# Expert outputs of a mixture-of-experts block: one accumulated table in DRAM, or two tables with plain writes

## The chip, the cores and the metric

The kernel runs on one core of a Trainium2 chip. The metric is device time in microseconds (us) from start to end of one execution; lower is better. TensorE does the matmuls, VectorE and ScalarE the elementwise work, GpSimd (POOL) the indirect DMAs and a few small operations, and SyncE (SP) issues the plain DMAs. All DMAs run on the core's 16 DMA engines.

## The reference

2048 tokens of 128 numbers (8 sequences of 256), three sublayers, each added to the stream `x`:

```python
x = x + 0.5 * ffn(layernorm(x), ...)
x = x + attn(layernorm(x), Wq, Wk, Wv, Wo)
x = x + 0.5 * ffn(layernorm(x), ...)
```

The two ffn sublayers have the same weights. Each is a shared feed-forward net of 1024 hidden units over all tokens, plus 8 experts of 512 hidden units. A router picks the best two experts for each token, and an expert takes its first 320 tokens:

```python
topk_p, topk_i = jax.lax.top_k(probs, 2)
rw = topk_p / jnp.sum(topk_p, axis=-1, keepdims=True)
dispatch = order[:, :capacity]                      # [8, 320] token numbers
xg = xf[dispatch]
eout = (silu(xg @ rg) * (xg @ ru)) @ rd             # per expert
contrib = eout * (w * valid)[..., None]
routed = zeros_like(xf).at[dispatch.reshape(-1)].add(contrib.reshape(-1, h))
return silu(x @ sg) * (x @ su) @ sd + routed
```

So a token gets at most two contributions, one of its first choice and one of its second. The attention has 16 heads of width 8, and its softmax is over that width.

## The kernel before

The stream `X` stays in SBUF, 16 tiles of 128 tokens, taken in 4 chunks (`c`) of 512 tokens. The hidden units are cut into slots of 128: for a slot TensorE does the gate and up products (`gate_up`, L427 to L429), ScalarE the silu (L616), VectorE the product into `Hd` (`hidden`, L709), and TensorE two slots later the down product (`down`, L449 shared, L452 expert). A shared unit (one chunk) has 8 slots, an expert has 4 with 320 columns. There are 64 slots per layer. In layer 0 the order is shared chunks 0 and 1, half of chunk 2, the 8 experts, the other half of chunk 2, chunk 3; in layer 1 shared chunks 0 to 2, the 8 experts, chunk 3.

Everything else is put between the slots by tables written out by hand (`TENSOR_STAGES`, `SCALAR_STAGES`, `VECTOR_STAGES`, by half slots, and `POOL_STAGES`, a plain list). Each engine runs its own list in order, and semaphores join them; an operation that waits holds all behind it on its engine.

How tokens reach an expert and come back:

- GpSimd scatters the normalised rows of each tile into `rows_dram[l]`, at the place that the expert's list gives them (`dispatch`, L983), once for the first choice and once for the second: 64 indirect DMAs. A row has 132 numbers: 128 of the token, its id (`COL_ID`), its first expert (`COL_E0`) and two weights. Places that no token takes hold `init_row`, with an id behind the last token.
- SP loads an expert's 320 rows into `xg` (L372, L376), a ring of six. It waits first until the scatter of six experts ago has landed.
- After the expert's matmuls TensorE turns the output (`out_turn`, L509), and VectorE writes it, times the weight `wsl`, into `yw` (L841), a ring of two; it waits until the scatter of two experts ago has landed. The weights come from three small operations (L822 to L824, in `gathered`).
- GpSimd adds `yw` into the table `sums_dram[l]` by three indirect DMAs with `compute_op=ALU.add` (128, 128 and 64 rows of 512 bytes; `add_outputs`, L997). Since two experts may hold the same token, the expert before must have landed:

```python
if g:
    pool.wait_ge(added, 16 * NB * g)
```

- SP has zeroed the table before (`init_sums`, L336, L338), for layer 0 in the loading stage, for layer 1 after it has issued the loads of layer 0's last expert. When all 8 experts have landed it reads the table back, 256 KB for each chunk, into `sums`, a ring of two (L386); the third read waits for the first add.
- VectorE adds it into `X` (`add_sums`, L847): `combine(c)` in layer 0 at half slots 116, 120, 120 and 122, `finish(c)` in layer 1 at half slots 251, 253, 255 and 258. The last slot is 127, at half slot 254. Behind `combine(c)` follow the attention's statistics (`a_stats`), GpSimd's power (`attn_pow`), the normalised rows on ScalarE (`a_apply`, L594) and TensorE's `a_turn` (L516) and `a_gram`. Behind the last `finish` follow the last shared output (`out_add`, L830) and the store of `out`.

Of the kernel before, what the change touches and what calls it, by code (L numbers as in the profile page):

```python
# [13 lines left out]
P = 128  # L14
# [71 lines left out]
def macaron_block_kernel(nc, x, w_gate_up, w_down, w_attn, w_router, consts, out):  # L86
# [36 lines left out]
    FAR = 4096  # L123
    LN_EPS = 1e-5
# [5 lines left out]
    RAW_RING, XG_RING, H_RING, XA_RING = 4, 6, 3, 3  # L130
# [42 lines left out]
    with ExitStack() as ctx:  # L173
# [11 lines left out]
        sums_dram = [nc.dram_tensor(f"sums_{l}", [T + P, H], F32, kind="Internal").ap() for l in range(LAYERS)]  # L185
# [31 lines left out]
        xgT_lo = sb("xgT_lo", [P, 2, CAP], F32R)  # L217
        wsl = sb("wsl", [P, XG_RING, NB])
        yw = sb("yw", [P, 2, NB, H])
        sums = sb("sums", [P, 2, TPC, H])  # L220
# [71 lines left out]
        added = sem("added")  # L292
# [17 lines left out]
        def gidx(l, e):  # L310
            return l * E + e

# [6 lines left out]
        def _(sp):  # L319
# [14 lines left out]
            def init_sums(l):  # L334
                for c in range(CHUNKS):
                    sp.dma_start(sums_dram[l][c * C:(c + 1) * C, :].rearrange("(p t) h -> p (t h)", p=P), zeros[:])\  # L336
                        .then_inc(sums_init[l], 16)
                sp.dma_start(sums_dram[l][T:T + P, :], zeros[:, 0:H]).then_inc(sums_init[l], 16)  # L338
# [22 lines left out]
            for l in range(LAYERS):  # L361
                for e in range(E):
                    g = gidx(l, e)
                    if l == 0 and 2 <= e <= 4:
                        for p in range(PIECES - 10 + 2 * e, PIECES - 8 + 2 * e):
                            piece(p)
                    if e == 0:
                        sp.wait_ge(dispatched[l], 16 * TOP * TILES)
                    if g >= XG_RING:
                        sp.wait_ge(added, 16 * NB * (g - XG_RING + 1))  # L370
                    full = CAP // P
                    sp.dma_start(xg[:, g % XG_RING, 0:full, :],  # L372
                                 rows_dram[l][e * CAP:e * CAP + full * P, :].rearrange("(j p) c -> p j c", p=P))\
                        .then_inc(rows_in[g % XG_RING], 16)
                    for r0, n in BLOCKS[full:]:
                        sp.dma_start(xg[0:n, g % XG_RING, full, :],  # L376
                                     rows_dram[l][e * CAP + r0:e * CAP + r0 + n, :]).then_inc(rows_in[g % XG_RING], 16)
                if l == 0:
                    init_rows(1)
                    init_sums(1)  # L380
                sp.wait_ge(added, 16 * NB * E * (l + 1))
                for c in range(CHUNKS):
                    k = l * CHUNKS + c
                    if k >= 2:
                        sp.wait_ge(combined, k - 1)
                    sp.dma_start(sums[:, k % 2, :, :],  # L386
                                 sums_dram[l][c * C:(c + 1) * C, :].rearrange("(t p) h -> p t h", p=P))\
                        .then_inc(sums_in[k % 2], 16)
# [299 lines left out]
        def _(dve):  # L688
# [125 lines left out]
            def gathered(le):  # L814
                l, e = le
                g = gidx(l, e)
                r = g % XG_RING
                dve.wait_ge(xg_hi_done, g + 1)
                dve.tensor_tensor(xgT_lo[:, g % 2, :], psM[0][:, 0:CAP], xgT_hi[:, g % 2, :].bitcast(F32), ALU.subtract)\
                    .then_inc(xg_lo_done, 1)  # L820

                then(dve.tensor_scalar(wsl[:, r, :], xg[:, r, :, COL_E0], float(e), None, ALU.is_equal))  # L822
                then(dve.tensor_tensor(wsl[:, r, :], wsl[:, r, :], xg[:, r, :, COL_DW], ALU.mult))
                then(dve.tensor_tensor(wsl[:, r, :], wsl[:, r, :], xg[:, r, :, COL_W1], ALU.add))  # L824
# [9 lines left out]
            def out_turn(u):  # L834
# [3 lines left out]
                if g >= 2:  # L838
                    dve.wait_ge(added, 16 * NB * (g - 1))
                for j, (r0, n) in enumerate(BLOCKS):  # L840
                    ins = dve.tensor_scalar(yw[0:n, g % 2, j, :], psM[1][0:n, j * P:(j + 1) * P],  # L841
# [3 lines left out]
            def add_sums(k, c):  # L845
                dve.wait_ge(sums_in[k % 2], 16 * (k // 2 + 1))
                ins = dve.tensor_tensor(X[:, tiles_of(c), :], X[:, tiles_of(c), :], sums[:, k % 2], ALU.add)  # L847
# [85 lines left out]
        def _(pool):  # L933
            steps = [0]

            def then(ins):
# [7 lines left out]
            pool.iota(init_row[:, COL_ID:COL_ID + 1].bitcast(U32), pattern=[[0, 1]], base=T, channel_multiplier=1)\  # L944
                .then_inc(pool_const, 1)

            then(pool.iota(XN[:, :, COL_ID].bitcast(U32), pattern=[[P, TILES]], base=0, channel_multiplier=1))
# [41 lines left out]
            def add_outputs(l, e):  # L989
                g = gidx(l, e)  # L990
                pool.wait_ge(out_read, unit_of[(EXPERT, l, e)] + 1)
                if e == 0:
                    pool.wait_ge(sums_init[l], 16 * (CHUNKS + 1))
                if g:
                    pool.wait_ge(added, 16 * NB * g)
                for j, (r0, n) in enumerate(BLOCKS):
                    pool.indirect_dma_start(  # L997
                        out=sums_dram[l],
                        out_offset=bass.IndirectOffsetOnAxis(ap=xg[0:n, g % XG_RING, j, COL_ID:COL_ID + 1].bitcast(U32), axis=0),
                        in_=yw[0:n, g % 2, j, :], in_offset=None, compute_op=ALU.add,  # L1000
                    ).then_inc(added, 16)
# [47 lines left out]
```

## Time and profile before

| | |
|---|---|
| median of 3 runs | 337.44 us (336.42 to 339.32) |
| span of the profiled execution, first to last instruction | 334.6 us |
| own time of the profiled execution outside its span | not listed; the median of the runs is 2.84 us above the span |
| mean granted TensorE clock | 0.960 |
| TensorE busy | 295.4 us (88%) |
| VectorE busy | 188.3 us (56%) |
| GpSimd busy | 164.1 us (49%) |
| ScalarE busy | 125.2 us (37%) |
| moved by DMA | 25.84 MB, mean 77 GB/s |

Busy shares are means over stages with different limits, and pipelined matmuls count as busy for longer than the engine needs them. The page's chain of work that ended last is followed back from the last instruction, at each step to what released it. The waits list who stood for whom. A timeline row has start, duration, engine, line, operation, tensors and, in brackets, the idle time of the engine before it with what ended that idle time.

### The profile page before, as it was taken

The numbers are of one execution on the slowest core, as the hardware profiler recorded it, in microseconds if no ns is written. First come the engines' busy times: TensorE is split into PE (matmuls) and PEld (weight loads), VectorE is DVE, ScalarE is ACT, GpSimd is POOL, SyncE is SP. The second block draws the span as 40 slices with busy tenths as digits, with TensorE's granted clock in tenths as the row PEclk, the third lists the DMA queues.
The fourth block names the chain that finished last, engine by engine and source line by source line (L and its number), as shares of the span: only waits on it lengthen the run. The fifth ranks groups of instructions, "written<-read, shape, count | busy, mean of one in ns | idle before, by whom it ended". The sixth has DMA issues, their size and how long they took to land.

```text
span 334.6 us, 5361 instructions
## 1 busy us (share of the span) xinstructions
PE 295.4 (88%) x1774; PEld 256.7 (77%) x1774; DVE 188.3 (56%) x686; ACT 125.2 (37%) x282; POOL 164.1 (49%) x157
## 2 busy tenths in 40 slices
PE   0599979999999999909977999979999999999944
PEld 0489768888888888808856989859889888888844
DVE  3998565368745644227667678635434556554414
ACT  2374335246434333205642444342232443433210
POOL 5558787600653666613121767781700465556620
PEclk9999979999999999987996999999999999999995
DMA  8939425147339223231000101100031133222246
GB/s 222 300 91 342 178 69 150 46 109 201 37 54 303 22 22 29 21 87 50 2 1 0 34 32 35 55 13 1 0 84 41 10 47 42 24 20 20 24 81 188
DMA packets 32235, 25.84 MB, mean 77 GB/s; under 512 B 3601, under 2 KB 27592, under 8 KB 32080
## 3 DMA queue, kind: packets, MB, share of 16 engines
q1 hardware_dynamic: 23984, 19.96, 20.9%
q0 software_dynamic: 7936, 5.34, 11.7%
q10 hardware_dynamic: 288, 0.20, 0.4%
q8 instruction: 14, 0.23, 0.3%
q14 instruction: 13, 0.11, 0.1%
HBM read 14.18 MB, written 12.93 MB: 81 GB/s over the span
## 4 chain that ended last, share of the span: by engine, by line
PE 34%; POOL 23%; DMA 20%; issue 13%; DVE 6%; ACT 2%; POOLq 1%; SPq 0%; DVEq 0%
DMA sums<-yw,xg 15%; POOL sums L997 15%; PE psD L449 8%; POOL rows L983 7%; PE psG L427 3%; PE psG L428 3%; PE psG L429 3%; PE psU L429 3%; PE psU L427 3%; DMA sums<-sums 3%; PE psU L428 3%; PE psM L475 2%; PE psD L452 1%; DMA X<-x 1%; PE psM L527 1%
## 5 line engine op out<-in xcount | busy, mean ns | idle before, releaser
L709 DVE TENSOR_TENSOR Hd<-S,psU 128x512 f32<-128x512 f32 (+1 forms) x128 | 74.7, 584 | 81.7 <-ACT S L616 74.9
L616 ACT ACTIVATE S<-psG 128x512 f32<-128x512 f32 (+1 forms) x128 | 66.1, 516 | 129.2 <-PE psU L429 128.9
L997 POOL DMA_INDIRECT sums<-yw,xg x48 | 72.9, 1519 | 83.9 <-DVE yw L841 39.2
L983 POOL DMA_INDIRECT rows<-XN,place_u x64 | 64.2, 1002 | 30.5 <-issue 17.2
L449 PE MATMUL psD<-wd,Hd 128*128 128x128 f32 x512 | 71.5, 285 | 4.8 <-DVE Hd L709 4.8
L449 PEld LDWEIGHTS psD<-wd,Hd 128*128 128x128 f32 x512 | 69.0, 201 | 8.6 <-DVE Hd L709 5.0
L452 PE MATMUL psD<-Hd,wd 128*128 128x320 f32 x128 | 44.8, 432 | 0.0
L427 PE MATMUL psG<-xT_hi,wgu_hi 128*128 128x512 f32 x64 | 32.7, 511 | 8.5 <-DVE Hd L709 8.5
L427 PE MATMUL psG<-xgT_hi,wgu_hi 128*128 128x320 f32 x64 | 32.1, 502 | 0.0
L957 POOL TENSOR_TENSOR rstd<-var_eps,mhalf 128x4 f32<-128x4 f32 x12 | 13.0, 1081 | 37.5 <-DVE var_eps L730 37.4
L429 PE MATMUL psG<-xT_hi,wgu_lo 128*128 128x512 f32 x64 | 26.2, 409 | 0.0
L428 PE MATMUL psG<-xT_lo,wgu_hi 128*128 128x512 f32 x64 | 26.1, 408 | 0.0
L427 PE MATMUL psU<-xT_hi,wgu_hi 128*128 128x512 f32 x64 | 26.1, 407 | 0.0
L429 PE MATMUL psU<-xT_hi,wgu_lo 128*128 128x512 f32 x64 | 26.0, 407 | 0.0
L428 PE MATMUL psU<-xT_lo,wgu_hi 128*128 128x512 f32 x64 | 25.9, 404 | 0.0
L594 ACT ACTIVATE XN<-X,shift,rstd 128x128 f32<-128x128 f32 x44 | 18.1, 485 | 16.4 <-POOL shift L958 16.3
L841 DVE TENSOR_SCALAR yw<-psM,wsl 128x128 f32<-128x128 f32 (+1 forms) x48 | 13.7, 341 | 14.2 <-PE psM L509 9.7
L452 PEld LDWEIGHTS psD<-Hd,wd 128*128 128x128 f32 x128 | 21.1, 189 | 0.3
L427 PEld LDWEIGHTS psG<-xT_hi,wgu_hi 128*128 128x128 f32 x64 | 12.6, 197 | 9.7 <-DVE Hd L709 9.2
L429 PE MATMUL psU<-xgT_hi,wgu_lo 128*128 128x320 f32 x64 | 19.8, 309 | 0.0
L428 PE MATMUL psU<-xgT_lo,wgu_hi 128*128 128x320 f32 x64 | 19.8, 309 | 0.0
L429 PE MATMUL psG<-xgT_hi,wgu_lo 128*128 128x320 f32 x64 | 19.8, 309 | 0.0
(123 smaller groups left out, 469.3 us busy)
## 6 DMA issues: line engine op xcount, KB each, us to landing
raw<-w_gate_up SPq DMA_DIRECT2D x20, 256.0 KB, 3.1
rows<-init_row SPq DMA_DIRECT2D x2, 1320.0 KB, 10.2
xg<-rows SPq DMA_DIRECT2D x16, 132.0 KB, 2.4
wd<-w_down SPq DMA_DIRECT2D x1, 2048.0 KB, 9.9
sums<-zeros SPq DMA_DIRECT2D x8, 256.0 KB, 5.1
sums<-sums SPq DMA_DIRECT2D x8, 256.0 KB, 3.0
X<-x SPq DMA_DIRECT2D x4, 256.0 KB, 4.8
rows<-XN,place_u POOLq DMA_INDIRECT x64, 2.3
```

Source lines behind the costliest of these rows:

```text
L427: pe.matmul(ps[:, 0:N], wgu_hi[:, o:o + P], hi, start=True, stop=False)
L428: pe.matmul(ps[:, 0:N], wgu_hi[:, o:o + P], lo, start=False, stop=False)
L429: mm = pe.matmul(ps[:, 0:N], wgu_lo[:, o:o + P], hi, start=False, stop=True)
L449: mm = pe.matmul(psD[u % 2][:, tokens], Hd[:, n % H_RING, tokens], wd[:, ht * P:(ht + 1) * P], start=(k == 0 and t == 0), stop=(k == tiles ...
L452: mm = pe.matmul(psD[u % 2][:, 0:N], wd[:, ht * P:(ht + 1) * P], Hd[:, n % H_RING, 0:N], start=(k == 0), stop=(k == tiles - 1))
L594: ins = act.activation(XN[:, t, 0:H], X[:, t, :], ACT.Identity, bias=shift[:, k, t:t + 1], scale=rstd[:, k, t:t + 1])
L616: act.activation(S[:, n % 2, 0:N], psG[n % 2][:, 0:N], ACT.Silu).then_inc(silu_done, 1)
L709: dve.tensor_tensor(Hd[:, n % H_RING, 0:N], S[:, n % 2, 0:N], psU[n % 2][:, 0:N], ALU.mult)\
L841: ins = dve.tensor_scalar(yw[0:n, g % 2, j, :], psM[1][0:n, j * P:(j + 1) * P], wsl[0:n, g % XG_RING, j:j + 1], None, ALU.mult)
L957: then(pool.tensor_tensor(rstd[:, k, ts], var_eps[:, k, ts], mhalf[:], ALU.pow))
L983: pool.indirect_dma_start(out=rows_dram[l], out_offset=bass.IndirectOffsetOnAxis(ap=place_u[:, l, k, c * TPC + t:c * TPC + t + 1], axis=0) ...
L997: pool.indirect_dma_start(out=sums_dram[l], out_offset=bass.IndirectOffsetOnAxis(ap=xg[0:n, g % XG_RING, j, COL_ID:COL_ID + 1].bitcast(U32 ...
```

## The change

Each token's two contributions go to two tables of `TABLE = T + P` rows in one DRAM tensor: the first choice to rows from 0, the second to rows from `TABLE`. No row is written twice by a token, so the writes need no sum and no order, and the read-back takes both tables. `COL_ID` now holds a float, the token's number plus `TABLE`, and VectorE forms the row `home` = id - `TABLE` x (the expert is the token's first).

```diff
-    RAW_RING, XG_RING, H_RING, XA_RING = 4, 6, 3, 3
+    RAW_RING, XG_RING, YW_RING, H_RING, XA_RING = 4, 6, 3, 3, 3
...
+        def scatter_landed(eng, g):
+            eng.wait_ge(scattered[g % YW_RING], 16 * NB * (g // YW_RING + 1))
...
             def init_sums(l):
-                for c in range(CHUNKS):
-                    sp.dma_start(sums_dram[l][c * C:(c + 1) * C, :].rearrange("(p t) h -> p (t h)", p=P), zeros[:])\
-                        .then_inc(sums_init[l], 16)
-                sp.dma_start(sums_dram[l][T:T + P, :], zeros[:, 0:H]).then_inc(sums_init[l], 16)
+                for k in range(TOP):
+                    for c in range(CHUNKS):
+                        rows = sums_dram[l][k * TABLE + c * C:k * TABLE + (c + 1) * C, :]
+                        sp.dma_start(rows.rearrange("(p t) h -> p (t h)", p=P), zeros[:]).then_inc(sums_init[l], 16)
...
                     if g >= XG_RING:
-                        sp.wait_ge(added, 16 * NB * (g - XG_RING + 1))
+                        scatter_landed(sp, g - XG_RING)
...
-                sp.wait_ge(added, 16 * NB * E * (l + 1))
+                for e in range(E - YW_RING, E):
+                    scatter_landed(sp, gidx(l, e))
                 for c in range(CHUNKS):
                     k = l * CHUNKS + c
                     if k >= 2:
                         sp.wait_ge(combined, k - 1)
-                    sp.dma_start(sums[:, k % 2, :, :],
-                                 sums_dram[l][c * C:(c + 1) * C, :].rearrange("(t p) h -> p t h", p=P))\
-                        .then_inc(sums_in[k % 2], 16)
+                    for j in range(TOP):
+                        rows = sums_dram[l][j * TABLE + c * C:j * TABLE + (c + 1) * C, :]
+                        sp.dma_start(sums[:, k % 2, j], rows.rearrange("(t p) h -> p t h", p=P)).then_inc(sums_in[k % 2], 16)
...
-                then(dve.tensor_scalar(wsl[:, r, :], xg[:, r, :, COL_E0], float(e), None, ALU.is_equal))
-                then(dve.tensor_tensor(wsl[:, r, :], wsl[:, r, :], xg[:, r, :, COL_DW], ALU.mult))
+                then(dve.tensor_scalar(first[:], xg[:, r, :, COL_E0], float(e), None, ALU.is_equal))
+                dve.scalar_tensor_tensor(out=home[:, r, :], in0=first[:], scalar=-float(TABLE), in1=xg[:, r, :, COL_ID],
+                                         op0=ALU.mult, op1=ALU.add)
+                then(dve.tensor_tensor(wsl[:, r, :], first[:], xg[:, r, :, COL_DW], ALU.mult))
...
-                if g >= 2:
-                    dve.wait_ge(added, 16 * NB * (g - 1))
+                if g >= YW_RING:
+                    scatter_landed(dve, g - YW_RING)
...
             def add_sums(k, c):
-                dve.wait_ge(sums_in[k % 2], 16 * (k // 2 + 1))
-                ins = dve.tensor_tensor(X[:, tiles_of(c), :], X[:, tiles_of(c), :], sums[:, k % 2], ALU.add)
+                dve.wait_ge(sums_in[k % 2], 16 * TOP * (k // 2 + 1))
+                then(dve.tensor_tensor(X[:, tiles_of(c), :], X[:, tiles_of(c), :], sums[:, k % 2, 0], ALU.add))
+                ins = dve.tensor_tensor(X[:, tiles_of(c), :], X[:, tiles_of(c), :], sums[:, k % 2, 1], ALU.add)
                 ins.then_inc(combined, 1)
...
                 if e == 0:
-                    pool.wait_ge(sums_init[l], 16 * (CHUNKS + 1))
-                if g:
-                    pool.wait_ge(added, 16 * NB * g)
+                    pool.wait_ge(sums_init[l], 16 * TOP * CHUNKS)
                 for j, (r0, n) in enumerate(BLOCKS):
                     pool.indirect_dma_start(
                         out=sums_dram[l],
-                        out_offset=bass.IndirectOffsetOnAxis(ap=xg[0:n, g % XG_RING, j, COL_ID:COL_ID + 1].bitcast(U32), axis=0),
-                        in_=yw[0:n, g % 2, j, :], in_offset=None, compute_op=ALU.add,
-                    ).then_inc(added, 16)
+                        out_offset=bass.IndirectOffsetOnAxis(ap=home[0:n, g % XG_RING, j:j + 1], axis=0),
+                        in_=yw[0:n, g % YW_RING, j, :], in_offset=None,
+                    ).then_inc(scattered[g % YW_RING], 16)
```

`sums` grows to two chunks of two tables, and the two iotas of `COL_ID` (L944, L947) write floats.

## Rows read from the trace of the kernel before

**Rows 1.** The page's chain that ended last, shares of the span by line:
```profile
DMA sums<-yw,xg 15%; POOL sums L997 15%; PE psD L449 8%; POOL rows L983 7%; PE psG L427 3%; PE psG L428 3%; PE psG L429 3%; PE psU L429 3%; PE psU L427 3%; DMA sums<-sums 3%; PE psU L428 3%; PE psM L475 2%; PE psD L452 1%; DMA X<-x 1%; PE psM L527 1%
```

**Rows 2.** Waits of the whole span: us in total, times, longest:
```profile
POOL sums L997 <- DMA sums<-yw,xg: 34.9, 14, 4.9
DVE X L847 <- DMA sums<-sums: 18.6, 4, 9.5
```

**Rows 3.** Chain in order of time, end of layer 0: start, us, what:
```profile
130.86 1.56 POOL sums L997
...
138.41 1.56 POOL sums L997
...
142.13 2.93 DMA sums<-yw,xg
...
148.19 0.70 DVE X L847
```

**Rows 4.** Timeline of VectorE, layer 0's experts to the attention:
```profile
81.91 0.86 DVE L841 TENSOR_SCALAR yw<-psM,wsl 128x128 f32<-128x128 f32 x3 [0.79 <-PE psM L509]
...
91.01 0.17 DVE L824 TENSOR_TENSOR wsl<-wsl,xg 128x3 f32<-128x3 f32 x1
...
95.42 0.86 DVE L841 TENSOR_SCALAR yw<-psM,wsl 128x128 f32<-128x128 f32 x3 [0.79 <-PE psM L509]
...
122.76 0.86 DVE L841 TENSOR_SCALAR yw<-psM,wsl 128x128 f32<-128x128 f32 x3 [1.62 <-DMA sums<-yw,xg]
...
130.23 0.86 DVE L841 TENSOR_SCALAR yw<-psM,wsl 128x128 f32<-128x128 f32 x3 [1.23 <-DMA sums<-yw,xg]
...
137.98 0.68 DVE L830 SCALAR_TENSOR_TENSOR X<-psD,X 128x512 f32<-128x512 f32 x1
...
158.11 0.69 DVE L709 TENSOR_TENSOR Hd<-S,psU 128x512 f32<-128x512 f32 x1 [1.73 <-issue]
```

**Rows 5.** Timeline of TensorE, 124 to 155 us:
```profile
124.06 0.19 PEld L427 LDWEIGHTS psG<-xT_hi,wgu_hi 128*128 128x128 f32 x1 [0.72 <-DVE Hd L709]
...
150.43 0.79 PE L427 MATMUL psG<-xT_hi,wgu_hi 128*128 128x512 f32 x1 [8.30 <-DVE Hd L709]
...
154.50 0.60 PE L516 MATMUL psM<-cst,XN 128*128 128x128 f32 x4
```

**Rows 6.** Timeline of GpSimd, the last of layer 0's dispatch:
```profile
64.01 0.97 POOL L983 DMA_INDIRECT rows<-XN,place_u  x1 [0.30 <-issue]
```

**Rows 7.** Chain in order of time, the same scatter's landing:
```profile
64.01 2.12 DMA rows<-XN,place_u
```

**Rows 8.** The tile `sums`, GpSimd's instructions, duration in ns min/median/max:
```profile
L997 POOL DMA_INDIRECT sums<-yw,xg x48: 1413/1553/1782, 83.0 to 319.2; - x48
```

**Rows 9.** Chain in order of time, end of layer 1:
```profile
319.24 2.99 DMA sums<-yw,xg
...
322.25 3.05 DMA sums<-sums
...
331.15 0.69 DVE X L830
```

**Rows 10.** Busy time of one stretch, the first read-backs; last three: clock, DMA share, GB/s:
```profile
145.10:148.20 3.10, 0.00 (x0) 0.00 (x0) 0.01 (x1) 0.00 (x0) 0.00 (x0) 0.85 0.56 166
```

**Rows 11.** Timeline of ScalarE, rows for the attention of chunk 0:
```profile
152.38 1.65 ACT L594 ACTIVATE XN<-X,shift,rstd 128x128 f32<-128x128 f32 x4 [10.50 <-POOL shift L958]
```

**Rows 12.** Timeline of VectorE, end of layer 1:
```profile
309.75 0.86 DVE L841 TENSOR_SCALAR yw<-psM,wsl 128x128 f32<-128x128 f32 x3 [0.93 <-PE psM L509]
...
317.23 0.69 DVE L709 TENSOR_TENSOR Hd<-S,psU 128x512 f32<-128x512 f32 x1 [1.59 <-ACT S L616]
```

**Rows 13.** Timeline of SP's DMA issues, the zeroing of both layers:
```profile
24.74 2.42 SPq L336 DMA_DIRECT2D sums<-zeros  x4
...
47.93 6.92 SPq L323 DMA_DIRECT2D raw<-w_gate_up  x4
...
99.52 6.54 SPq L336 DMA_DIRECT2D sums<-zeros  x4
```

More of the change, by code:

```diff
@@ L123, in macaron_block_kernel @@
     FAR = 4096
+    TABLE = T + P
     LN_EPS = 1e-5
@@ L184, in macaron_block_kernel @@
         rows_dram = [nc.dram_tensor(f"rows_{l}", [E * CAP, ROW], F32, kind="Internal").ap() for l in range(LAYERS)]
-        sums_dram = [nc.dram_tensor(f"sums_{l}", [T + P, H], F32, kind="Internal").ap() for l in range(LAYERS)]
+        sums_dram = [nc.dram_tensor(f"sums_{l}", [TOP * TABLE, H], F32, kind="Internal").ap() for l in range(LAYERS)]
         cst = sb("cst", [P, 3 * P])
@@ L217, in macaron_block_kernel @@
         xgT_lo = sb("xgT_lo", [P, 2, CAP], F32R)
+        first = sb("first", [P, NB])
         wsl = sb("wsl", [P, XG_RING, NB])
-        yw = sb("yw", [P, 2, NB, H])
-        sums = sb("sums", [P, 2, TPC, H])
+        home = sb("home", [P, XG_RING, NB], U32)
+        yw = sb("yw", [P, YW_RING, NB, H])
+        sums = sb("sums", [P, 2, TOP, TPC, H])
         stat = sb("stat", [P, LAYERS + 1, TILES, 6])
@@ L291, in macaron_block_kernel @@
         xg_turned, xg_hi_done, xg_lo_done = sem("xg_turned"), sem("xg_hi_done"), sem("xg_lo_done")
-        added = sem("added")
+        scattered = [sem(f"scattered{i}") for i in range(YW_RING)]
         sums_in = [sem(f"sums_in{i}") for i in range(2)]
@@ L837, in out_turn @@
                 dve.wait_ge(out_turned, experts_before(u + 1))
-                if g >= 2:
-                    dve.wait_ge(added, 16 * NB * (g - 1))
+                if g >= YW_RING:
+                    scatter_landed(dve, g - YW_RING)
                 for j, (r0, n) in enumerate(BLOCKS):
-                    ins = dve.tensor_scalar(yw[0:n, g % 2, j, :], psM[1][0:n, j * P:(j + 1) * P],
+                    ins = dve.tensor_scalar(yw[0:n, g % YW_RING, j, :], psM[1][0:n, j * P:(j + 1) * P],
                                             wsl[0:n, g % XG_RING, j:j + 1], None, ALU.mult)
@@ L943, in _ @@
             then(pool.memset(quarter[:], 0.25))
-            pool.iota(init_row[:, COL_ID:COL_ID + 1].bitcast(U32), pattern=[[0, 1]], base=T, channel_multiplier=1)\
-                .then_inc(pool_const, 1)
-            then(pool.iota(XN[:, :, COL_ID].bitcast(U32), pattern=[[P, TILES]], base=0, channel_multiplier=1))
+            pool.iota(init_row[:, COL_ID:COL_ID + 1], pattern=[[0, 1]], base=T + TABLE, channel_multiplier=1,
+                      allow_small_or_imprecise_dtypes=True).then_inc(pool_const, 1)
+            then(pool.iota(XN[:, :, COL_ID], pattern=[[P, TILES]], base=TABLE, channel_multiplier=1,
+                           allow_small_or_imprecise_dtypes=True))
             then(pool.iota(iota_e[:], pattern=[[1, E]], base=0, channel_multiplier=0, allow_small_or_imprecise_dtypes=True))
```

## The prediction

> **What bounds the kernel now.** First the chain that ended last, by line [rows 1]: the landing of the accumulating scatter and GpSimd's own work on it (L997) hold 15% each, more than any TensorE line. Then the waits [rows 2]: GpSimd waits 34.9 us in all for its own scatter to land, at 14 of its 16 experts, and VectorE waits 18.6 us for the summed table to come back into SBUF. Then the chain in order of time around the end of layer 0 [rows 3]: two scatters 1.86 us apart, the third at 142.13 (two steps from 138.41), 2.93 us until it has landed, then the read-back, and only at 148.19 the add into X (`combine(0)`, L847). An expert therefore costs GpSimd about 7.45 us (start at 130.86, next start at 138.41), while TensorE needs about 6.75 us for one, as the yw writes of experts 0 and 2 show (81.91 and 95.42, which no scatter held up, [rows 4]). GpSimd falls behind, and the debt is paid where somebody needs the sums: at `combine(0)` and at `finish(0)`. Everywhere else the queue of scatters is off the path.
>
> What the debt costs at `combine(0)`: VectorE is through with its last job at 138.66 (137.98 + 0.68) and stands 9.5 us [rows 2, 4]; the hidden products wait behind the add in VectorE's order, so TensorE stands 8.30 us, until 150.43 [rows 5]. A smaller part comes before: the yw writes of experts 6 and 7 were released by old scatters, after 1.62 and 1.23 us of idle where a write released by its matmul has 0.79 or, beside shared slots, 0.93 [rows 4, 12]; so they came 0.8 and 0.3 us late. The first also held the product behind it, and TensorE's next weight load stood 0.72 us [rows 5]; I take 0.6 of it, so everything is 0.9 us late when expert 7 is written.
>
> **The chain between GpSimd's experts goes (the wait on `added`).** Each scatter now writes a row of its own, and GpSimd waits only for yw. What it costs then: the trace has no plain scatter of yw, but it has 64 plain scatters of XN rows of 528 bytes, 0.97 us each and 1.27 us apart (0.97 + 0.30 of issue), the last landing 2.12 us after its start [rows 6, 7]. The accumulating ones take 1.55 us, 1.86 apart, and land in 2.93 to 2.99 [rows 3, 8, 9]. I take the plain price: engine and operation are the same, the rows about as long, and only the sum is missing. An expert then costs GpSimd 3 x 1.27 = 3.8 us, well under TensorE's 6.75, so no debt builds up. The ends of the bound are 1.27 and 1.86 us apart, 2.12 and 2.99 us to landing.
>
> The Trainium skill, page "DMA: Bandwidth & Descriptors", section "Anatomy of one DMA — SWDGE (gpsimd) path", fits about 2.0 us plus bytes over 436 GB/s to any DMA from GpSimd and knows no surcharge for a sum. By it the landing would save nothing, where the rows differ by 0.86 us; the forecast would be 1.7 us later (0.86 at either end).
>
> **Layer 0, step by step.** Expert 7's yw is written at 130.23 + 0.86 - 0.9 = 130.2. Scatters start 0.3 later, at 130.5; the third at 133.05; landed at 135.2. SP reads back two tables per chunk. One read takes 3.05 us [rows 9]. Two reads in flight already move together: 166 GB/s over 3.1 us is 0.51 MB, both of them, by 148.2 [rows 10]. Now four are queued at once (1.05 MB), so I take 3.45 us for the first pair, with 3.05 and 4.25 as ends. The sums are there at 138.65; VectorE is free at 137.76. `combine(0)` moves from 148.19 to 138.65, by 9.5 us.
>
> **What is late next.** Each chunk has a second add: 8 times 0.73 us (0.70 in [rows 3] and the issue of one more). The first of these lies on the path: statistics, GpSimd's power, the normalised rows (152.38 + 1.65 = 154.03) and the attention transposes at 154.50 [rows 5, 11] follow each other. They come at 154.03 - 9.5 + 0.73 = 145.2, where TensorE, let go at 141.6 with one gate_up and one down at full clock (2.5 us) ahead of it, arrives about 144.2, so the move there is about 9.2 us. Of the other three adds, VectorE's idle 1.73 us before the product at 158.11 [rows 4] takes some: 4 x 0.73 - 1.73 = 1.2 us of lateness stay, and about half of it reaches TensorE through the next chunk's rows. Net 8.7 us; the ends are 9.5 (adds free) and 6.6 (all four in full). The matmuls after the present stall run at the lower clock (first one 0.79 us, [rows 5]); with the stall gone they don't, but since the chain through VectorE sets 145.2, I give that nothing.
>
> **The end of layer 1**, in the times of before, where the experts are not held up: yw of expert 7 is written at 309.75 + 0.86 = 310.6 [rows 12]; scatters 310.9, 312.2, 313.45; landed 315.6 instead of 322.25 [rows 9]. The pair of reads is there at 319.05; VectorE is free at 317.92 [rows 12]. Then VectorE in its order: two adds to 320.5; product to 321.15; two adds to 322.6; product to 323.3. The third pair is asked for at 320.5 (two buffers only) and is there at 323.75, the fourth at 322.6 + 3.25 = 325.85; adds to 327.3; last output add (L830, 0.69, [rows 9]) to 328.0; then the store, as long as now (334.6 - 331.84 = 2.76). The end is 330.75 instead of 334.6, so 3.85 us. The start of this tail gains 6.3 us; 2.5 are given back by second adds and pairs of reads, because there VectorE and SP take turns with nothing beside them.
>
> **Edits at no cost.** Zeroing: eight writes of 256 KB per layer for four and a small one. In layer 0 SP issues them at 24.7 and then waits anyway until 47.93; in layer 1 four took 6.54 us from 99.52 [rows 13], so eight end near 113, 22 us ahead of the read-back. They share the DMA with scatters and pieces of weights, whose waits have as much room. Without that cover the three more would cost about 5 us. `home`: one more VectorE operation of 0.17 us [rows 4] for each of 16 experts; VectorE stands 0.8 to 0.9 us before every yw write [rows 4, 12] and catches up within the expert, so nothing, and 16 x 0.17 = 2.7 us if that cover were gone. The iotas in another type, the third yw buffer and the finer semaphores: nothing. SP's loads of later experts come earlier.
>
> **Sum.** 8.7 + 3.85 = 12.5 us. The profiled span of 334.6 becomes 322.1. The median of the runs, 337.44, is 2.84 above the span; I keep that: 324.9, say 325.0.
>
> **Rivals.**
> (A) The scatter without a sum is as dear as with one (the rule above is half of this). Per end 2 x 0.59 + 0.86 = 2.04 us, twice: 329.1. For it: the 64-row scatter is hardly cheaper than the 128-row one (the least is 1.41, the median 1.55, [rows 8]), so the price is mostly fixed; against it: [rows 6].
> (B) The read-back and the adds are uncovered: pairs take 4.25 us (0.8 more in layer 0, twice 0.8 in the tail) and all four adds of layer 0 count (2.1 more): 4.5 us, 329.5. For it: VectorE is nearly full after 148 us. Against: the idle before 158.11.
> (C) Slower than before: GpSimd stays the pace, since a plain scatter with these indices takes much longer than XN's. The 24 scatters of a layer run back to back from 83.05 (0.28 after the first yw); `combine(0)` is then at 83.05 + 23P + 2.12 + 3.45. That equals 148.19 less 0.8 for the adds at P = 2.56 us. At P = 2.7 the first layer loses 3.4 us; the second, whose scatters now take 8 x 7.45 less the first 0.9 of issue = 58.7 us, takes 23 x 2.7 + 2.12 = 64.2 and gives back the 2.5 of above, so 8.0: about 349. It needs twice the pitch of any plain scatter in the trace.
> (D) Better than forecast: `combine(0)` at 137.8 (0.85), its adds free (0.8), pairs as quick as single reads (0.8): 322.5.
> (E) The change moves nothing, because `combine(0)` is held by something other than the scatter, such as SP still zeroing tables: 336. The 22 us of room speak against it.
>
> **How the numbers follow.** Forecast 0.57, A 0.14, B 0.12, C 0.03, D 0.09, E 0.05. About 1% is what a measurement can tell from no change here (the runs spread over 336.4 to 339.3). Faster by over 1% is all but C, E: 0.92; same 0.05; slower 0.03. The forecast with the uncertain half microseconds spans 322.5 to 328; with D, A and B the range is 321.5 to 331. A and B together would give 333.6 and lie outside.
>
> **What would show it.** GpSimd at L997's successor: mean near 1.0 us, pitch 1.27, no wait for its own scatter. No wait of yw for a scatter. VectorE's idle before the first `combine` about 1 us instead of 9.5, TensorE's 8.30 us stall all but gone, its clock whole there. The tail from the last scatter's landing to the end 15 to 16 us, against 12.4 now. Wrong would be: a scatter mean near 1.5, reads of over 4 us, or the 9.5 us coming back as TensorE idle between 145 and 175.

## The result, and the profile after

| | before | after |
|---|---|---|
| median of the runs | 338.34 us (336.42 to 339.32, 4 runs) | 327.87 us (326.77 to 329.16, 4 runs) |
| ratio | | 0.969 (95% interval 0.965 to 0.974) |
| profiled span | 334.6 us | 327.1 us |
| mean granted TensorE clock | 0.960 | 0.978 |

The change made the kernel 3.1% faster, 10.5 us by the medians. Measured twice more beside other kernels the ratio was 0.975 (0.971 to 0.980) and 0.971 (0.966 to 0.976), so 8.7 to 10.8 us by the medians. The forecast was 12.5 us and 325.0 us, with a range of 321.5 to 331. Each time is 1.8 to 1.9 us above the span of its own execution. The profiled execution of the kernel before was therefore the quickest of its four, and that of the changed kernel the second slowest of four; that is why the spans differ by 7.5 us only.

The page of the changed kernel, its chain by line and its groups of GpSimd scatters. It answers to [rows 1] and [rows 8]:

```profile
PE psD L459 10%; POOL rows L994 8%; PE psD L456 6%; PE psG L434 6%; PE psG L435 5%; PE psG L436 5%; PE psU L434 5%; PE psU L435 5%; PE psU L436 5%; DMA sums<-sums 3%; PE psM L509 2%; POOL sums L1006 2%; PE psM L516 2%; POOL rstd L968 1%; DVE stat L727 1%
...
L1006 POOL DMA_INDIRECT sums<-yw,home x48 | 45.3, 943 | 97.5 <-DVE yw L850 87.8
L994 POOL DMA_INDIRECT rows<-XN,place_u x64 | 64.1, 1002 | 31.5 <-issue 16.9
```

The scatter with its landing, 30% of the chain before, has 2% left, and TensorE leads. A scatter of yw takes 0.94 us on the mean against 1.52. The idle time before it has another releaser, too: 87.8 of the 97.5 us are GpSimd waiting for yw, the rest is issue, and nothing waits for a scatter. The waits say the same, against [rows 2]:

```profile
POOL sums L1006 <- DVE yw L850: 87.8, 16, 21.2
...
DVE X L856 <- DMA sums<-sums: 4.5, 5, 1.6
```

The chain around the end of layer 0, start, us, what, against [rows 3]:

```profile
132.57 0.96 POOL sums L1006
...
133.84 0.95 POOL sums L1006
...
135.09 2.12 DMA sums<-yw,home
137.31 0.37 SPq L395
137.72 3.24 DMA sums<-sums
141.06 0.70 DVE X L856
141.78 0.70 DVE X L857
```

The pitch is 1.26 us and the landing of the last scatter, 64 rows, 2.12 us, as taken from the plain scatters of rows. `combine(0)` starts at 141.06 instead of 148.19. In the timelines VectorE's idle before it is 0.87 us, not 9.5, and TensorE's stall is 0.34 us where it was 8.30 [rows 5]; it stands 1.19 us at the attention's first transposes instead, waiting for the normalised rows:

```profile
144.02 0.50 PE L434 MATMUL psG<-xT_hi,wgu_hi 128*128 128x512 f32 x1 [0.34 <-DVE Hd L716]
...
147.76 0.63 PE L523 MATMUL psM<-cst,XN 128*128 128x128 f32 x4 [1.19 <-ACT XN L601]
...
154.23 1.16 PE L534 MATMUL psM<-XN 128*128 128x128 f32 x8 [0.39 <-ACT XN L601]
...
190.45 1.16 PE L534 MATMUL psM<-XN 128*128 128x128 f32 x8 [0.83 <-ACT XN L601]
```

VectorE at the end of layer 1, against [rows 9] and [rows 12]; L856 and L857 are the two adds of a chunk:

```profile
304.69 0.86 DVE L850 TENSOR_SCALAR yw<-psM,wsl 128x128 f32<-128x128 f32 x3 [0.93 <-PE psM L516]
...
314.42 0.69 DVE L856 TENSOR_TENSOR X<-X,sums 128x512 f32<-128x512 f32 x1 [1.57 <-DMA sums<-sums]
315.14 0.69 DVE L857 TENSOR_TENSOR X<-X,sums 128x512 f32<-128x512 f32 x1
...
316.85 0.69 DVE L856 TENSOR_TENSOR X<-X,sums 128x512 f32<-128x512 f32 x1 [0.28 <-DMA sums<-sums]
...
319.60 0.69 DVE L856 TENSOR_TENSOR X<-X,sums 128x512 f32<-128x512 f32 x1 [0.61 <-DMA sums<-sums]
...
322.18 0.69 DVE L856 TENSOR_TENSOR X<-X,sums 128x512 f32<-128x512 f32 x1 [1.17 <-DMA sums<-sums]
...
323.64 0.69 DVE L839 SCALAR_TENSOR_TENSOR X<-psD,X 128x512 f32<-128x512 f32 x1
```

SP asked for the first of these reads at 310.62. From there to the end of the span are 16.5 us; before, from 322.25 [rows 9] to 334.6, it was 12.4. So of the 11.6 us by which the tail starts sooner, 4.1 are given back. The chain through it, in order of time, goes by the second chunk's pair, which is there 6.2 us after the first request, and then by the fourth pair, which is asked for when the second chunk's adds are through:

```profile
312.12 4.70 DMA sums<-sums
...
318.69 3.40 DMA sums<-sums
```

**Where the two traces differ at the start.** At the first yw the changed kernel is not even but 1.95 us behind (against 81.91, [rows 4]):

```profile
83.86 0.86 DVE L850 TENSOR_SCALAR yw<-psM,wsl 128x128 f32<-128x128 f32 x3 [0.80 <-PE psM L516]
```

The granted clock of TensorE tells most of it. Busy time of two stretches, the clock is the third figure from the end; first before, then after:

```profile
43.00:49.00 6.00, 5.26 (x29) 4.64 (x30) 4.59 (x14) 2.69 (x7) 4.64 (x5) 0.72 0.14 38
69.00:75.00 6.00, 5.96 (x45) 5.56 (x45) 4.80 (x11) 3.83 (x8) 0.00 (x0) 1.00 0.34 91
```
```profile
43.00:49.00 6.00, 4.81 (x34) 4.31 (x35) 4.48 (x14) 2.70 (x7) 4.89 (x5) 1.00 0.15 45
69.00:75.00 6.00, 5.51 (x30) 5.31 (x31) 4.04 (x10) 2.89 (x6) 0.00 (x0) 0.72 0.28 71
```

A part of the stretch at 1.2 GHz stands at 45 us in the one and at 70 us in the other. At 45 it costs little, since TensorE has to wait for expert 0's rows at 69 anyway (0.44 us before, 2.23 after); at 70 it falls into the experts. All kernels tried below have the same work for TensorE up to there. Of the thirteen profiles of kernels with two tables seven have the stretch at 70 us, one (serial_wait) has it at 45 as the kernel before has, and five have it at neither. So where it falls changes from execution to execution, and the zeroing, the one part of the change that comes earlier, is tried by itself below. Compared like with like, with the 1.95 us put back, the span fell by 9.5 us. serial_wait, as quick as the changed kernel by its ratio, has the stretch in its profile where the kernel before has it, and a span 9.4 us shorter.

### The profile page after: what moved, and what is told of

It is laid out like the page before. It is cut to its first block, busy times and chain, and to the rows that moved or that the text cites. A ratio compares the mean times of both kernels' runs of the same rounds, so it can differ in the third digit from the quotient of the medians.

```text
span 327.1 us, 5386 instructions
## 1 busy us (share of the span) xinstructions
PE 292.3 (89%) x1774; PEld 254.5 (78%) x1774; DVE 196.5 (60%) x710; ACT 125.3 (38%) x282; POOL 136.4 (42%) x157
## 4 chain that ended last, share of the span: by engine, by line
PE 55%; POOL 12%; issue 10%; DVE 10%; DMA 7%; ACT 2%; SPq 1%; POOLq 1%; DVEq 0%
PE psD L459 10%; POOL rows L994 8%; PE psD L456 6%; PE psG L434 6%; PE psG L435 5%; PE psG L436 5%; PE psU L434 5%; PE psU L435 5%; PE psU L436 5%; DMA sums<-sums 3%; PE psM L509 2%; POOL sums L1006 2%; PE psM L516 2%; POOL rstd L968 1%; DVE stat L727 1%
## 5 line engine op out<-in xcount | busy, mean ns | idle before, releaser
L1006 POOL DMA_INDIRECT sums<-yw,home x48 | 45.3, 943 | 97.5 <-DVE yw L850 87.8
L456 PEld LDWEIGHTS psD<-wd,Hd 128*128 128x128 f32 x512 | 66.3, 194 | 4.9 <-DVE Hd L716 1.4
L456 PE MATMUL psD<-wd,Hd 128*128 128x128 f32 x512 | 68.9, 279 | 1.2 <-DVE Hd L716 1.2
L434 PE MATMUL psU<-xgT_hi,wgu_hi 128*128 128x320 f32 x64 | 19.9, 311 | 0.0
```

The source lines that it names most:

```text
L434: pe.matmul(ps[:, 0:N], wgu_hi[:, o:o + P], hi, start=True, stop=False)
L456: mm = pe.matmul(psD[u % 2][:, tokens], Hd[:, n % H_RING, tokens], wd[:, ht * P:(ht + 1) * P], start=(k == 0 and t == 0), stop=(k == tiles ...
L1006: pool.indirect_dma_start(out=sums_dram[l], out_offset=bass.IndirectOffsetOnAxis(ap=home[0:n, g % XG_RING, j:j + 1], axis=0), in_=yw[0:n, ...
```

## The experiments

All edits are to the changed kernel, and each ratio is to the kernel before, run beside it on the same chip.

**again.** No edit.

> The changed kernel once more, so that the others of this call have it beside them on the same chip. Expected ratio to the kernel before 0.969 (0.965 to 0.974). If the 1.9 us that the changed kernel's trace lost at about 70 us (TensorE idle 2.2 us and a half-rate clock after it) is chance, some executions have it and some do not, 2 us apart.

Measured 329.32 us, ratio 0.975 (0.971 to 0.980), with the low clock at 71 us as in the first profile. Its first read to end is 16.4 us.

**serial_wait, sum_no_wait, sum_and_wait.** The change does two things to a scatter: it takes the sum out and it takes the wait out. With these three every combination of the two is there, all of them with two tables and two reads. Of the edits below serial_wait has the first alone, sum_no_wait the second alone, and sum_and_wait both.

```diff
                 if e == 0:
                     pool.wait_ge(sums_init[l], 16 * TOP * CHUNKS)
+                if g:
+                    scatter_landed(pool, g - 1)
...
-                        in_=yw[0:n, g % YW_RING, j, :], in_offset=None,
+                        in_=yw[0:n, g % YW_RING, j, :], in_offset=None, compute_op=ALU.add,
```

> The changed kernel with GpSimd's wait for the scatters of the expert before put back, the writes staying plain. Theory 1 (what pays is that an expert now costs GpSimd less than it costs TensorE): an expert costs GpSimd 0.69 + 2 x 1.27 + 2.12 = 5.4 us with the wait, still under TensorE's 6.7, so the time stays that of the changed kernel within 0.5 us, ratio 0.969. Theory 2 (what pays is that the scatters are no longer in a chain): most of the gain is lost, 334 us or more, ratio 0.99 to 1.0.

> The changed kernel with accumulating scatters into its two tables, without the wait between experts. Theory 1: three scatters at 1.86 us are 5.6 us, under TensorE's 6.7, so no debt; each end of a layer gets later by 2 x 0.59 + 0.86 = 2.0 us, 4.1 us in all, about 332 us, ratio 0.981. If the sum itself were what made GpSimd late, it would be near the kernel before, 338 us.

> The changed kernel with both accumulating scatters and the wait between experts; only the two tables, the second reads and the second adds remain of the change. Theory 1: GpSimd's pace is 7.45 us per expert again, all the debt is back, and the second reads and adds cost some 5 us on top (0.7 to 2 in layer 0, 3 to 4 in the tail): 343 us, ratio 1.015. Theory 2 says the same.

| two tables | no wait between experts | with the wait |
|---|---|---|
| plain writes | 0.975 (again) | 0.970 (0.966 to 0.974) |
| accumulating writes | 0.989 (0.985 to 0.992) | 1.017 (1.013 to 1.022) |

With plain writes the wait costs nothing. GpSimd in serial_wait at the last experts of layer 0 waits for yw, and the scatter before has long landed. At 14 of the 16 experts it is like that. The other two are the fourth and fifth of layer 0, while SP zeroes layer 1's tables (96.87 to 106.4 us): there the scatters of the third expert took 5.3 to 6.5 us to land, and GpSimd stood for them, until 2.2 us after yw was ready at the one and 1.0 us at the other. At the sixth it had caught up. The first line is the fourth expert's, the others are the last ones:

```profile
105.89 0.96 POOL L1008 DMA_INDIRECT sums<-yw,home  x1 [5.18 <-DMA sums<-yw,home]
...
123.81 0.96 POOL L1008 DMA_INDIRECT sums<-yw,home  x1 [3.21 <-DVE yw L850]
125.08 0.96 POOL L1008 DMA_INDIRECT sums<-yw,home  x1 [0.30 <-issue]
126.33 0.90 POOL L1008 DMA_INDIRECT sums<-yw,home  x1 [0.30 <-issue]
131.32 0.96 POOL L1008 DMA_INDIRECT sums<-yw,home  x1 [4.09 <-DVE yw L850]
```

With accumulating writes taking the wait out keeps GpSimd up as well, but not for free. In sum_no_wait:

```profile
123.15 1.56 POOL L1006 DMA_INDIRECT sums<-yw,home  x1 [1.48 <-DVE yw L850]
125.01 1.56 POOL L1006 DMA_INDIRECT sums<-yw,home  x1 [0.30 <-issue]
126.87 1.43 POOL L1006 DMA_INDIRECT sums<-yw,home  x1 [0.30 <-issue]
```

Its price over the changed kernel, 0.989 against 0.975 and 0.971, is 4.6 to 6 us, where 4.1 were expected. In its trace the two ends hold 4.3 of them: from expert 7's yw to the first add into X are 11.95 us in layer 0 against 9.62, and from expert 7's yw to the first read 7.94 against 5.93 in layer 1. The rest is not explained; three of its four executions show a granted clock of 0.959 to 0.970, where the changed kernel beside it shows 0.975 to 0.979. Both together are what the change would be without its gain: the debt of before with the second reads and adds on top, 1.7% slower than before (1.5% expected). So theory 1 holds: what decides is whether an expert costs GpSimd less than TensorE's 6.7 us, and either part of the change alone brings it under. Theory 2 falls: the chain as such costs nothing here, where a landing is short beside the pace.

**one_read_one_add, two_reads_one_add.** They divide what the second table costs, and leave the second choices out of the result for it. The edit of the loop is in one_read_one_add alone (which also waits for one read and not for two), that of the adds in both.

```diff
-                    for j in range(TOP):
+                    for j in range(1):
...
-                then(dve.tensor_tensor(X[:, tiles_of(c), :], X[:, tiles_of(c), :], sums[:, k % 2, 0], ALU.add))
-                ins = dve.tensor_tensor(X[:, tiles_of(c), :], X[:, tiles_of(c), :], sums[:, k % 2, 1], ALU.add)
+                ins = dve.tensor_tensor(X[:, tiles_of(c), :], X[:, tiles_of(c), :], sums[:, k % 2, 0], ALU.add)
```

> The changed kernel reads back and adds only the table of first choices; the contributions of the second choices are left out of the result. It gives the price of the second read and the second add together. The forecast put it at 0.8 us net in layer 0 plus 2.5 in the tail, 3.3 us; the changed kernel's trace says 0.9 to 1.9 in layer 0 (combine is later, TensorE waits 1.19 and 0.39 us for rows of the attention) plus 4.2 in the tail (16.6 us from the last landing to the end, where the kernel before had 12.4), 5 to 6 us. If the forecast's shortfall lies here, this kernel is 5 to 6 us faster than the changed one (ratio 0.955 to 0.958 against 0.972); if it lies in the clock or in chance, 3 us (0.963).

> The changed kernel reads both tables back but adds only the first; the contributions of the second choices are left out of the result. Against the one before it the second reads come back, against the changed kernel the second adds go. Adds alone: 3 x 0.73 = 2.2 us in the tail and 0.7 to 1.2 in layer 0, so 3 us faster than the changed kernel (ratio 0.963); the reads alone are then the rest, 2 to 3 us. If the reads cost nothing (hidden as the forecast's lower bound has it), this kernel equals the one with one read.

Measured 323.48 us, ratio 0.954 (0.949 to 0.960), and 327.09 us, ratio 0.965 (0.959 to 0.970). Against 0.972 for the changed kernel (the mean of its three ratios) the second table costs some 6 us: the reads 3.6 and the adds about 2.4 (2 to 3 and 3 were expected). The split by ratios is loose, since neighbouring intervals overlap; the traces show it better. SP's issue of the reads and the first add of the tail in one_read_one_add:

```profile
308.81 5.56 SPq L395 DMA_DIRECT2D sums<-sums  x4
```
```profile
311.76 0.69 DVE L856 TENSOR_TENSOR X<-X,sums 128x512 f32<-128x512 f32 x1 [0.72 <-DMA sums<-sums]
```

2.95 us for a single read. The same in two_reads_one_add:

```profile
309.66 7.96 SPq L395 DMA_DIRECT2D sums<-sums  x8
```
```profile
313.52 0.69 DVE L856 TENSOR_TENSOR X<-X,sums 128x512 f32<-128x512 f32 x1 [1.63 <-DMA sums<-sums]
```

3.86 us for a pair; the changed kernel has 3.80 (310.62 to 314.42). From the first read to the end of the span it is 12.4 us with one read, 15.0 with two reads and one add, 16.5 with all: in the tail the reads cost 2.6 us and the adds 1.5 (16.1 to 16.7 in four profiles, three of the changed kernel and that of serial_wait). In layer 0, from expert 7's yw to the attention's last Gram product, it is 56.8 us with one read, 57.5 with two reads and one add, 59.0 with all: 0.6 for the reads and 1.5 for the adds. In two_reads_one_add the stretch from `combine(0)` on is 47.7 us:

```profile
139.99 0.69 DVE L856 TENSOR_TENSOR X<-X,sums 128x512 f32<-128x512 f32 x1 [1.00 <-DMA sums<-sums]
...
187.69 1.16 PE L534 MATMUL psM<-XN 128*128 128x128 f32 x8 [0.48 <-ACT XN L601]
```

**pair_alone.** Is a pair slow because four reads are queued at once?

```diff
+                    if k % CHUNKS == 1:
+                        sp.wait_ge(sums_in[(k - 1) % 2], 16 * TOP * ((k - 1) // 2 + 1))
```

> The changed kernel, but SP asks for the second chunk's pair only when the first pair has landed. Theory (four reads queued at once share the DMA engines, which is why the first pair took 3.8 us and not 3.3): the first add of each layer comes 0.4 to 0.5 us sooner after the last scatter has landed, and in layer 0 all after it. In the tail the second pair then lands 3.3 us after the first, where VectorE wants it after 2.1 us, so the tail gets about 0.7 us longer. Together the same time within 0.5 us. Rival (a pair is slow by itself): the first add comes no sooner, and the whole is 1 to 2 us slower.

Measured 331.27 us, ratio 0.976 (0.969 to 0.982). SP asks for the tail's first pair at 313.69:

```profile
313.69 9.98 SPq L397 DMA_DIRECT2D sums<-sums  x8
```
```profile
317.52 0.69 DVE L858 TENSOR_TENSOR X<-X,sums 128x512 f32<-128x512 f32 x1 [1.60 <-DMA sums<-sums]
```

The pair alone takes 3.83 us, as long as with a second pair behind it. The theory of the shared queue falls, and the rival holds: two reads of 256 KB take 0.9 us longer than one, whoever else is queued. The whole is 3.0 us slower than the changed kernel beside it (again2), where the rival had 1 to 2; from the first read to the end it is 17.7 us instead of 16.1 to 16.7, and the rest is not explained (two of its four executions have a granted clock of 0.966).

How the 0.9 us come about stands in the changed kernel's own trace. SP asks for the second read of the pair 0.4 us after the first (311.02 and 310.62), and the second lands 3.37 us after its own start where the first landed 2.92 after its. The kernel before shows the same for two reads of different chunks. Its second read of the tail is asked for at 322.67, 0.42 us after the first, and lands 3.4 us later, 3.8 us after the first was asked for:

```profile
L386 SPq DMA_DIRECT2D sums<-sums x1: 497/497/497, 322.7 to 322.7; - x1
...
DMA to landing us min/median/max: 3.4/3.4/3.4
```

So the price of a pair could be read before the change was made. Whether two queues would ask for a pair sooner was not tried.

**ring4, ring4_again.** Four read-back buffers; the two new ones lie in the four buffers of the raw weights, which are free by then.

```diff
+        def sums_buf(k):
+            i = k % SUMS_RING
+            if i < 2:
+                return sums[:, i]
+            return raw[:, 2 * i - 4:2 * i - 2, :].rearrange("p j (t h) -> p j t h", h=H)
...
-                    if k >= 2:
-                        sp.wait_ge(combined, k - 1)
+                    if k >= SUMS_RING:
+                        sp.wait_ge(combined, k - SUMS_RING + 1)
```

> The changed kernel with four buffers for the read-back (the two more in the buffers of the weights, which are free by then), so that no read waits for an add. Theory: the third and fourth pair are asked for at once, and VectorE is the bound from the first pair on: 314.4 + 8 adds and two products and the last output add, 7.9 us, is 322.3 against 324.3 now, 2.0 us faster than the changed kernel (ratio 0.966 against 0.972). Rival: eight reads at once share the DMA, the first pair lands a microsecond later and eats half of it, 1 us or less.

> The version with four read-back buffers, measured again beside the changed kernel: 1.5 us faster than it (1 to 2 us), ratio to the kernel before 0.963 to 0.968.

Measured 326.61 us, ratio 0.963 (0.957 to 0.969), and 326.96 us, ratio 0.964 (0.959 to 0.969), the latter beside again2's 328.23 us, 0.971. The tail of ring4:

```profile
313.70 0.69 DVE L863 TENSOR_TENSOR X<-X,sums 128x512 f32<-128x512 f32 x1 [1.67 <-DMA sums<-sums]
...
316.06 0.69 DVE L863 TENSOR_TENSOR X<-X,sums 128x512 f32<-128x512 f32 x1 [0.22 <-DMA sums<-sums]
...
318.12 0.68 DVE L863 TENSOR_TENSOR X<-X,raw 128x512 f32<-128x512 f32 x1
...
319.64 0.69 DVE L863 TENSOR_TENSOR X<-X,raw 128x512 f32<-128x512 f32 x1
```

Once the first pair is there VectorE is hardly ever idle: the waits of 0.61 and 1.17 us of the changed kernel are gone. From the first read (309.79) to the end are 14.8 us instead of 16.5. The rival falls too: with eight reads queued the first pair takes 3.91 us, 0.1 more. In both profiles of it (14.8 and 15.0 us) this is the fastest tail of a kernel that computes everything, and the version is 3.6% faster than the kernel before. Against the changed kernel the intervals of the ratios overlap, so there the 1.3 to 1.7 us rest on the tail in the traces more than on the medians.

**ring4_presum.** As ring4, but GpSimd adds the two tables in layer 1, and VectorE adds their sum.

```diff
+            def presum(c):
+                k = CHUNKS + c
+                pool.wait_ge(sums_in[k % SUMS_RING], 16 * TOP * (k // SUMS_RING + 1))
+                pool.tensor_tensor(sums_buf(k)[:, 0], sums_buf(k)[:, 0], sums_buf(k)[:, 1], ALU.add)\
+                    .then_inc(presummed, 1)
```

> As ring4, and in layer 1 GpSimd adds the two tables of a chunk (four operations of 128x512) before VectorE adds one to the stream. If such an operation takes GpSimd about 1.1 us, VectorE loses four adds, and the end comes 0.5 to 1 us before ring4's. If it takes 2 us or more, the four come one behind the other after the first pair (314.4 + 4 x 2 = 322.4) and the end is later than ring4's by 1 us or more.

Measured 331.93 us, ratio 0.979 (0.973 to 0.984), 5 us slower than ring4. Of the four operations on GpSimd:

```profile
313.04 1.29 POOL L1026 TENSOR_TENSOR sums<-sums 128x512 f32<-128x512 f32 x1 [5.31 <-DMA sums<-sums]
315.43 1.26 POOL L1026 TENSOR_TENSOR sums<-sums 128x512 f32<-128x512 f32 x1 [1.10 <-DMA sums<-sums]
...
318.92 1.47 POOL L1026 TENSOR_TENSOR raw<-raw 128x512 f32<-128x512 f32 x1 [0.37 <-DMA raw<-sums]
```

An add is 1.3 us here against 0.69 on VectorE, and it waits for the read too, so the last add of VectorE starts at 320.49 where ring4's starts at 320.37: nothing won. The last output add starts at 321.22 against ring4's 321.10, yet the span is 329.9 against 324.6. So some 5 us lie behind it. They are not the stores: the last one of `out` is issued at 321.98 and has landed at 324.27, in ring4 at 321.86 and 324.15. They are GpSimd's closing DRAIN (L175), which starts at 318.88 and takes 10.74 us:

```profile
L175 POOLq DRAIN  x1: 10743/10743/10743, 318.9 to 318.9; - x1
```

It ends at 329.63, 9.2 us after GpSimd's last operation. In ring4 it ends at 317.65, also 9.2 us after GpSimd's last scatter, and in the kernel before at 328.58, 7.9 us after it; there the stores end later and hide it. Neither branch of the expectation had this.

**again2, zero_twice.** The changed kernel a third time, and in zero_twice layer 0's tables are zeroed twice.

```diff
             def init_sums(l):
+                if l == 0:
+                    for k in range(TOP):
+                        for c in range(CHUNKS):
+                            rows = sums_dram[l][k * TABLE + c * C:k * TABLE + (c + 1) * C, :]
+                            sp.dma_start(rows.rearrange("(p t) h -> p (t h)", p=P), zeros[:]).then_inc(zeroed, 16)
+                    sp.wait_ge(zeroed, 16 * TOP * CHUNKS)
```

> The changed kernel a third time, beside the three below. Ratio to the kernel before 0.972 (0.969 and 0.975 were measured).

> The changed kernel zeroes layer 0's two tables twice, one pass after the other, 2 MB more of writes at about 30 to 45 us (the change itself added 1 MB). The forecast says zeroing is free: same time as the changed kernel within 0.5 us. Rival: the changed kernel's loss of up to 2 us at the start of the experts comes from the zeroing traffic; then this kernel loses it in every execution, or 1 to 2 us more.

Measured 328.23 us, ratio 0.971 (0.966 to 0.976), and 328.59 us, ratio 0.969 (0.963 to 0.975): no difference, though the stretch in question carries 322 GB/s instead of 218. First the changed kernel, then zero_twice:

```profile
34.00:46.00 12.00, 9.70 (x71) 8.43 (x70) 6.17 (x30) 4.34 (x12) 9.54 (x10) 1.00 0.59 218
```
```profile
34.00:46.00 12.00, 9.63 (x70) 8.33 (x69) 6.46 (x30) 3.99 (x12) 9.66 (x10) 1.00 0.88 322
```

The profile of zero_twice has the low clock at 70 us, that of again2 has it neither at 45 nor at 70, and that of serial_wait at 45 (its two stretches of above read 0.72 and 1.00). Those two are at the span of 324.6 and 325.2 us, again and the first profile at 327.4 and 327.1. The rival expects the loss in every execution of zero_twice; one of its four has a span of 325.0 us, the others 326.6 to 327.1.

## Why the forecast was right, and where it was too large

- **The debt of GpSimd is what bound it, and it goes.** Right, and shown by the four combinations. The forecast did not say that either half would do; it read the change as the wait's removal with the cheaper write as a bound, while the cheaper write alone pays everything.
- **A plain scatter of yw costs what a plain scatter of XN rows does** (1.26 us apart for 1.27, the last landing after 2.12). Right. Rival A, as dear as the sum, falls for the changed kernel; its price, measured in sum_no_wait, is 4.6 to 6 us, not 4.1. The Trainium skill (page "DMA: Bandwidth & Descriptors", section "Anatomy of one DMA — SWDGE (gpsimd) path") gives a fixed part and a rate, from which 64 KB are an estimated 2.15 us. The 2.2 us that a plain scatter of 128 rows, 64 KB, takes to land agree; the 3.2 to 3.5 of an accumulating one do not.
- **Rival C falls**: GpSimd's pitch is 1.26, not 2.56.
- **`combine(0)` 9.5 us sooner.** 7.1 in the traces, with the 1.95 us of the start put back 9.1. The missing 0.3 to 0.4 are the first pair of reads.
- **Net 8.7 us after layer 0's adds.** At the last Gram product of the attention TensorE is 6.3 us ahead (190.45 against the line below), 8.25 with the 1.95 us put back. So from 7.1 the lead falls by 0.8, just what the forecast took off:

```profile
196.75 1.16 PE L527 MATMUL psM<-XN 128*128 128x128 f32 x8
```

- **That 0.8 is two errors that cancel, and so luck.** From `combine(0)` to that product are 48.6 us before, 49.4 in the changed kernel (49.4 to 49.9 in four profiles), and 47.7 in two_reads_one_add. The second adds cost 1.7 us there, twice the forecast; three waits for normalised rows (1.19, 0.39 and 0.83 us in the rows above) are where TensorE feels them. And with adds as few as before the stretch is 0.9 us shorter than before. From 148 to 154 us the granted clock is 0.50 before and 1.00 in the other two, which is the likely cause, though no run shows it by itself; the forecast gave that clock no worth.
- **A pair of reads takes 3.45 us at first and 3.25 later in the tail.** This is the term whose size cost the forecast most: it measured 3.75 in layer 0 and 3.7 to 3.9 in the tail. The 166 GB/s of [rows 10] say when the bytes had moved; the second of these two reads landed only at 148.87, 0.67 us after that stretch and 3.8 us after the first was asked for. From the first read to the end the forecast has 15.15 us, and 16.5 were measured. Of the 1.3 us between, half is the second chunk's pair, there after 6.2 us, on which the forecast has no wait, and half the fourth pair with 3.89 instead of 3.25. The forecast's own sign, 15 to 16 us from the last landing to the end, is missed with 16.6. So 3.85 us of gain in the tail became 2.4 (11.6 sooner at the read, less 4.1, less the 5.1 us by which expert 7's yw was already ahead at 304.69), 2.3 to 2.8 in four profiles.
- **The mechanism of rival B is therefore in the result**, with a good half of its 4.5 us: the second table costs about 6 us, where the forecast's own terms (0.8 net for adds, 2.5 in the tail, 0.4 for the longer first pair) made 3.7.
- **Zeroing, `home` and iotas free.** Right for zeroing (zero_twice). `home` was not tried by itself.
- **What lies between the layers.** The changed kernel has a stretch of low granted clock at 217 us that the profile before has not, and with it TensorE's lead falls from 6.3 to 5.1 us. again has it too, again2 and serial_wait don't, so it is not bound to the changed kernel; of the kernel before there is one profile only. At expert 7 of layer 1 the lead, each with its own shift at the first yw put back, is 6.8 to 7.8 us in four profiles, where the forecast carries 8.7.
- **The 2.84 us between span and median.** 1.8 of them belong to every execution; the other 1.0 is that the profiled one was quicker than the median. This leaves the 12.5 us as they are.
- Rival D is excluded by the tail. Rival E falls.

## What to carry to other kernels

A chain of waits costs only what it takes beyond the pace of the engine that feeds it, so before removing an order or the work in it, work out the pace with either alone; here each was enough. When one accumulated transfer becomes two plain ones, count the reader's side as fully as the writer's: the second reads and adds took back about 6 us, most of it at the end where nothing hides them. Read the landing time of a group of transfers from the landings in the trace, which are there even for a transfer that nobody waits for, and not from bytes per second. And look at what GpSimd does close to the end: in ring4_presum its last add, though off the path, set the end 9.2 us after it.

## What the runs showed of the hardware

- An indirect scatter of 128 rows of 512 bytes takes GpSimd 0.96 us when plain and 1.56 when accumulating, and lands 2.2 and 3.2 to 3.5 us after its start. For 64 rows it is 0.90 and 1.43 us, landing after 2.12 and 2.9 to 3.0, so the price is mostly per instruction. Beside the zeroing of 2 MB a plain one landed after 5.3 to 6.5 us (serial_wait, third expert).
- Two reads of 256 KB asked for 0.4 us apart are there after 3.8 us and one after 2.95; a second pair queued behind changes nothing for the first (3.80 and 3.83).
- GpSimd's add of two 128x512 float operands in SBUF took 1.26 to 1.47 us, VectorE's 0.69. GpSimd's closing DRAIN ended 9.2 us after its last operation in the changed kernel, ring4 and ring4_presum, 7.9 in the kernel before.
- The same code up to 70 us showed its first stretch at 1.2 GHz at 45 us, at 70 us or not at all. Ahead of it TensorE was idle for 2.57 us at 43.74 in the kernel before and for 2.23 at 69.49 in the changed one; but in again 1.83 us of idle there were followed by the low clock, and in again2 2.16 us were not, so these idle times alone don't tell the cases apart. With the stretch at 70 the first yw comes at 83.4 to 84.0 us, without it at 81.9 to 82.6. That is as much as ring4 gains; small effects in such a kernel are better read from a stretch of the trace than from the total.
